# Moving the low half of the context split from GpSimd to VectorE in a two-word-precision attention stage

## The chip, the cores and the metric

One core of a Trainium2 chip. The metric is the device time of one execution in microseconds, the median of several runs. Engine names are those of the profile: PE (TensorE matmul), PEld (its weight loads), DVE (VectorE), ACT (ScalarE), POOL (GpSimd), SP (SyncE, which issues the DMAs here).

## The reference, cut to what matters

```python
x = x + xattn(layernorm(x), ctx_768, ...)   # x (2,512,512), ctx (2,8192,384), 16 heads of 32
    q = (x @ Wq + bq); k = (y @ Wk + bk); v = (y @ Wv + bv)
    attn = softmax(q k^T / sqrt(32)); out = attn @ v
    h = relu(out @ W1 + b1); return h @ W2 + b2
# then a mamba block with its feed-forward, and a quantised feed-forward with LoRA
...
```

The change lies in the cross-attention alone, in how the context `y` is split into a high and a low word so that keys and values come out of single-pass matmuls with nearly full float32 precision.

## The kernel before, in words

The attention stage takes the first three quarters of the time. The 8192 context rows of each of the 2 batches are cut into chunks of 1024 (16 chunks in all, 0 to 15); for each chunk the 16 heads are done in 4 groups of 4 heads. A group is 32 units (8 tiles of 128 keys by 4 heads), so a chunk is 128 units. I number the units of a chunk 0 to 127 and call that number the phase.

PE walks through steps `i`. Step `i` holds: the A matmul (line 1714), raw scores for the running maximum of a group 41 units ahead; the score matmul of unit u = i + 2 (line 1740); every eighth step a burst (16 or so value matmuls, line 1753, and every other time the row sums, line 1765); and a piece of side work, the projection of keys (K, line 1691) or values (V, line 1698) of the group two ahead. The side work reads the split context.

DVE reduces each A result to a maximum (`empty`, line 979, one per step). The A results go through two PSUM banks, so PE's A of step n + 2 waits for DVE's reduction of step n. Once in 32 steps DVE also forms the new maximum (`new_max`, lines 1012 to 1017), adds the outputs (line 999), and twice it makes the low word of the keys (`low_keys`, line 970). When the second half of a group's keys has its low word (phase 10, 42, 74 or 106), SP issues 12 DMAs that stack them (`stack_keys`, line 626) and behind them, in the same queue, the load of the next group's key weights `Wkg` (line 671), which the first K piece of the next group waits for.

ACT computes the exponentials (line 1439), and drains K and V (lines 1422, 1428). POOL adds four tiles of exponentials together before the row sums: runs of three adds (line 837), each over 128x2048 with both inputs in SBUF, with a rescale of the output sums (line 814) ahead of every second run. Run r adds tiles 4r to 4r + 3.

The context of a chunk lies in SBUF as `cT` (three slices f of 128 rows, 1024 columns, in two halves). ACT copies it to the rounded high word `cTh` (`high_context`, line 1394), and `cTl = cT - cTh` is written over `cT`. For the first chunk DVE makes the low words, f by f (line 948); for the other 15 POOL does, all three slices of a half in one 128x1536 subtraction (`low_context` in the POOL block, line 822). ACT makes the three high slices of a half in one go, at phase 34 for the first half and 58 for the second (`HIGH_AT`); POOL has the low word of the first half ahead of run 2 of a chunk, and that of the second behind the first add of run 3 (`LOW_AT`). These are for the chunk that comes next. Its first K piece, at step phase 51 minus 2, needs `cTl` of the first half; its second K unit, from phase 67, that of the second half.

In DVE's loop a step runs like this, and its order matters here:

```python
for i in range(STEPS):
    x_low = side_ends(i - 1)
    for x in work_at(i):
        empty(x)
    if x_low and x_low[0] == "K":
        low_keys(x_low)
```

Of the kernel before, what the change touches and what calls it, by code (L numbers as in the profile page):

```python
# [8 lines left out]
F32 = mybir.dt.float32  # L9

F32R = mybir.dt.float32r
ALU = mybir.AluOpType
# [4 lines left out]
NB = 2  # L17
# [6 lines left out]
KC = CD // P  # L24
# [3 lines left out]
NG = NH // HG  # L28
CH = 1024
NCH = SEQ // CH  # L30
MT = CH // P
# [29 lines left out]
UPG = HG * MT  # L61
# [23 lines left out]
KS = 3  # L85


HIGH_AT = {34: 0, 58: 1}


LOW_AT = {2: (0, 0), 3: (1, 2)}
P_SLOTS = 4
BURST = 2
BURSTS = NGT * MT // BURST
NSUM = 4
RUNS = NGT * MT // NSUM
CHUNK_RUNS = NG * MT // NSUM
ADDS = NSUM - 1
STEPS = (NGT - 1) * UPG + T_LAG + 2

# [42 lines left out]
    return x[0] != "Q" and pieces[-1] == PIECES[x[0]] - 1  # L143


def high_at(i):

    u = i + SB_AHEAD
    c, half = u // (NG * UPG) + 1, HIGH_AT.get(u % (NG * UPG))
    return [(c, half, f) for f in range(KC)] if half is not None and c < NB * NCH else []  # L150


def low_at(run, n):

    c = run // CHUNK_RUNS + 1
    half, at = LOW_AT.get(run % CHUNK_RUNS, (None, None))
    return (c, half) if at == n and c < NB * NCH else None


LEAD_SIDE, LEAD_WORK, LEAD_IN = lead_in()  # L160
# [17 lines left out]
def side_ends(i):  # L178

    part = side_at(i)  # L180
    return part[0] if part and last_piece(*part) else None
# [79 lines left out]
def emit(nc, t_in, out):  # L261
    with ExitStack() as ctx:
        def sem(name):
            return ctx.enter_context(nc.semaphore(name))

        def sb(name, shape, dt=F32, c=ctx):
            return c.enter_context(nc.sbuf_tensor(name, shape, dt))
# [25 lines left out]
        s_chi = [sem(f"s_chi{i}") for i in range(2)]  # L293
        s_clo = [sem(f"s_clo{i}") for i in range(2)]
# [78 lines left out]
        at = 0  # L373
# [31 lines left out]
        cTh = sb("cTh", [P, KC, CH], F32R, att)  # L405
        with ExitStack() as c:
            cT = sb("cT", [P, KC, CH], c=c)
        cTl = sb("cTl", [P, KC, CH], F32R, att)
# [102 lines left out]
        def barrier(eng, n):  # L511

            eng.drain().then_inc(s_bar, 1)
            eng.wait_ge(s_bar, 5 * (n + 1))
# [34 lines left out]
        def work_count(x):  # L549

            return WORK_POS[x] + 1

        def work_bank(x):

            return ps[:, WORK_POS[x] % WORK_BANKS, :]
# [235 lines left out]
        @block.gpsimd  # L791
        def _(pool):
            pool.memset(ident[:], 0.0).then_inc(s_ident, 1)
            pool.wait_ge(s_ident, 1)
            pool.affine_select(out=ident[:], in_=ident[:], compare_op=ALU.not_equal, fill=1.0, base=0,
                               pattern=[[-1, P]], channel_multiplier=1).then_inc(s_ident, 1)
            pool.memset(ones[:], 1.0).then_inc(s_ones, 1)
            pool.wait_ge(s_ones, 1)
            pool.wait_ge(s_norm[0], NT)
            pool.memset(Oacc[:], 0.0).then_inc(s_zero, 1)  # L800
            pool.wait_ge(s_zero, 1)
            for g in range(KS - 1):
                pool.memset(ks[3 * HD:SROWS, g * HG:(g + 1) * HG, :].bitcast(F32), 1.0).then_inc(s_ones, 1)
                pool.wait_ge(s_ones, g + 2)

            def rescale(of):

                pool.wait_ge(s_alpha, of + 1)
                if of >= NG:
                    pool.wait_ge(s_wfree, work_count(("D", of - NG)) + WORK_BANKS)  # L810
                if of // NG == NCH:
                    pool.wait_ge(s_osave, (of % NG + 1) * 16)
                r = slice(of % NG * HG * NT, (of % NG + 1) * HG * NT)
                pool.tensor_tensor(Oacc[:, r, :], Oacc[:, r, :],
                                   al[:].unsqueeze(2).broadcast_to([P, HG * NT, HE]),
                                   ALU.mult).then_inc(s_resc, 1)

            def low_context(c, i):

                part = slice(i * CH // 2, (i + 1) * CH // 2)  # L820
                pool.wait_ge(s_chi[i], (c + 1) * KC)
                pool.tensor_tensor(cTl[:, :, part], cT[:, :, part], cTh[:, :, part].bitcast(F32),
                                   ALU.subtract).then_inc(s_clo[i], KC)

            for run in range(RUNS):
                if low_at(run, 0):
                    low_context(*low_at(run, 0))
                if run * NSUM % MT == 0:
                    rescale(run * NSUM // MT)
                acc = psum[:, run % 2, :]  # L830
                if run >= 2:
                    pool.wait_ge(s_den, run - 1)
                for n in range(ADDS):
                    tile = NSUM * run + n + 1
                    pool.wait_ge(s_exp, HG * (tile + 1))
                    before = pf[:, (tile - 1) % P_SLOTS, :] if n == 0 else acc
                    pool.tensor_tensor(acc, before, pf[:, tile % P_SLOTS, :], ALU.add).then_inc(s_sum, 1)  # L837
                    pool.wait_ge(s_sum, run * ADDS + (n + 1))
                    if n == 0 and low_at(run, 2):
                        low_context(*low_at(run, 2))  # L840

            barrier(pool, 0)
            for i in range(2):
                pool.wait_ge(s_absmax, i + 1)
                pool.partition_all_reduce(qstat[:, i, 1:2], qstat[:, i, 0:1], P,  # L845
                                          bass.bass_isa.ReduceOp.max).then_inc(s_allmax, 1)

        @block.vector
        def _(dve):
# [124 lines left out]
            def empty(x):  # L974
                dve.wait_ge(s_work, work_count(x))
                src = work_bank(x)
                if x[0] == "A":
                    of, n = divmod(x[1], HG * A_UNITS)
                    dve.tensor_reduce(pm[:, n // BLK, n % BLK:n % BLK + 1], src, AX.X, ALU.max  # L979
                                      ).then_inc(s_wfree, 1)  # L980
                    if n == HG * A_UNITS - 1:
                        new_max(x, of)
                elif x[0] == "M":
                    rows = src[0:HG * NT, 0:P]
                    dve.tensor_copy(Th[:], rows).then_inc(s_mhalf, 1)
                    dve.wait_ge(s_mhalf, x[1] + 1)
                    dve.tensor_tensor(Tl[:], rows, Th[:].bitcast(F32), ALU.subtract
                                      ).then_inc(s_wfree, 1)
                else:
                    g = x[1] % NG  # L990
                    o = Oacc[:, g * HG * NT:(g + 1) * HG * NT, :].rearrange("p (j t) e -> p j t e", j=HG)
                    if x[0] == "T":
                        dve.wait_ge(s_resc, x[1] + 1)
                        o = o[:, :, :, 0:HD]
                        parts = src.rearrange("p (t j d) -> p j t d", t=NT, j=HG)
                    else:
                        o = o[:, :, :, HD]
                        parts = src.rearrange("p (t j d) -> p j t d", t=NT, j=HG)[:, :, :, 0]
                    dve.tensor_tensor(o, o, parts, ALU.add).then_inc(s_wfree, 1)
# [35 lines left out]
            for i in range(STEPS):  # L1035
                x_low = side_ends(i - 1)
                for x in work_at(i):
                    empty(x)
                if x_low and x_low[0] == "K":
                    low_keys(x_low)  # L1040

# [167 lines left out]
            for j in range(PAIRS):  # L1209
                slot = j % S_SLOTS  # L1210
                n = j // KD
# [161 lines left out]
        def _(act):  # L1373
# [16 lines left out]
            def high_context(c, i, f):  # L1390

                part = slice(i * CH // 2, (i + 1) * CH // 2)
                act.wait_ge(s_ctx[i], 16 * (c + 1))
                act.copy(cTh[:, f, part], cT[:, f, part]).then_inc(s_chi[i], 1)
# [64 lines left out]
            for i in range(STEPS):  # L1459
                side = side_ends(i - 1)  # L1460
                if side and side[0] == "K":
                    take_side(side)
                if i + SB_AHEAD < UNITS:
                    probabilities(i + SB_AHEAD)
                if side and side[0] == "V":
                    take_side(side)
                for part in high_at(i):
                    high_context(*part)
                if i % UPG == 1 and 1 <= i // UPG <= NGT:
                    take_out(i // UPG - 1)  # L1470
                if i % UPG == BURST * HG + 1 and 1 <= i // UPG <= NGT:
                    take_sums(i // UPG - 1)
                for x in work_at(i):
                    if x[0] == "M":
                        shrink(x[1])
# [135 lines left out]
            for j in range(PAIRS):  # L1611
                b, i = divmod(j, S_ALL)
# [5 lines left out]
                for s in range(S_STEP):  # L1618
                    n = S_STEP * q + s
# [466 lines left out]
```

## Time and profile before

| | |
|---|---|
| median of 3 runs | 3222.08 us (3217.79 to 3226.74) |
| the profiled execution | 3226.74 us, its span 3224.9 us |
| PE, DVE, ACT, POOL busy in the span | 3062.7, 2261.7, 1695.5, 1944.0 us |
| mean granted TensorE clock | 0.978 of full speed |

A row of a group of instructions reads: line, engine, operation, output <- inputs, shapes, count | busy us, mean ns | idle time of the engine ahead of them and what ended it. A row of the timeline reads: start us, duration us, engine, line, operation, tiles, count of instructions merged, and in brackets the idle time before it.

### The profile page before, as it was taken

The numbers are of one execution on the slowest core, as the hardware profiler recorded it, in microseconds if no ns is written. First come the engines' busy times: TensorE is split into PE (matmuls) and PEld (weight loads), VectorE is DVE, ScalarE is ACT, GpSimd is POOL, SyncE is SP. The second block draws the span as 40 slices with busy tenths as digits, with TensorE's granted clock in tenths as the row PEclk, the third lists the DMA queues.
The fourth block names the chain that finished last, engine by engine and source line by source line (L and its number), as shares of the span: only waits on it lengthen the run. The fifth ranks groups of instructions, "written<-read, shape, count | busy, mean of one in ns | idle before, by whom it ended". The sixth has DMA issues, their size and how long they took to land.

```text
span 3224.9 us, 41368 instructions
## 1 busy us (share of the span) xinstructions
PE 3062.7 (95%) x15384; PEld 1834.8 (57%) x15384; DVE 2261.7 (70%) x3635; ACT 1695.5 (53%) x2967; POOL 1944.0 (60%) x490
## 2 busy tenths in 40 slices
PE   7899999999999999999999999999979877799999
PEld 4566666666666666666666666666524333344477
DVE  7677777777777677777777777777726799995753
ACT  1566665666666566666666666666631546330121
POOL 1588887988888787888889788888850000000000
PEclk9999999999999999999999999999989988899999
DMA  5422232232223233232223222322131112124100
GB/s 154 120 50 70 65 80 60 60 74 70 70 50 80 64 93 90 62 83 59 70 55 90 60 60 67 77 70 50 45 125 51 40 52 105 52 79 158 66 14 17
DMA packets 100684, 230.14 MB, mean 71 GB/s; under 512 B 22850, under 2 KB 27970, under 8 KB 99234
## 3 DMA queue, kind: packets, MB, share of 16 engines
q1 hardware_dynamic: 100484, 227.49, 25.8%
q8 instruction: 123, 2.02, 0.3%
q14 instruction: 77, 0.63, 0.1%
HBM read 114.46 MB, written 8.06 MB: 38 GB/s over the span
## 4 chain that ended last, share of the span: by engine, by line
PE 82%; DVE 13%; issue 2%; ACT 1%; POOL 1%; DMA 1%; SPq 0%; ACTq 0%; DVEq 0%; POOLq 0%
PE ps L1753 15%; PE ps L1714 15%; PE ps L1740 12%; PE ps L1667 9%; PE ps L1698 9%; PE ps L1691 6%; DVE pm L979 6%; PE ps L1939 4%; PE ps L1765 3%; PE ps L1903 3%; PE ps L1919 2%; DVE bx L1215 1%; PE ps L1726 1%; PE ps L1722 1%; DVE bx L1161 1%
## 5 line engine op out<-in xcount | busy, mean ns | idle before, releaser
L979 DVE TENSOR_REDUCE pm<-ps 128x1 f32<-128x512 f32 x2048 | 1406.8, 691 | 653.4 <-PE ps L1714 580.8
L1439 ACT ACTIVATE pf<-ps 128x512 f32<-128x512 f32 x2048 | 1215.1, 600 | 809.6 <-PE ps L1740 735.0
L837 POOL TENSOR_TENSOR psum<-psum,pf 128x2048 f32<-128x2048 f32 x256 | 1176.5, 4596 | 140.0 <-ACT pf L1439 128.5
L1714 PE MATMUL ps<-ks,qs 96*128 96x512 f32 x2048 | 855.5, 418 | 26.3 <-DVE pm L979 24.1
L1740 PE MATMUL ps<-qs,ks 98*128 98x512 f32 x2048 | 815.7, 399 | 2.9 <-ACT pf L1439 2.7
L837 POOL TENSOR_TENSOR psum<-pf 128x2048 f32<-128x2048 f32 x128 | 585.9, 4577 | 212.8 <-ACT pf L1439 212.7
L1714 PEld LDWEIGHTS ps<-ks,qs 96*128 96x128 f32 x2048 | 387.7, 189 | 316.7 <-issue 213.1
L1753 PE MATMUL ps<-pf,V 128*32 128x512 f32 x4096 | 495.4, 601 | 0.0
L1740 PEld LDWEIGHTS ps<-qs,ks 98*128 98x128 f32 x2048 | 391.7, 191 | 51.4 <-ACT pf L1439 12.2
L845 POOL PARTITION_ALL_REDUCE qstat<-qstat x2 | 0.7, 365 | 643.5 <-DVE qstat L1251 643.5
L1691 PE MATMUL ps<-cTh,Wkg 128*128 128x512 f32 x732 | 296.4, 405 | 21.9 <-issue 18.7
L1753 PEld LDWEIGHTS ps<-pf,V 128*32 128x32 f32 x4096 | 107.1, 109 | 246.3 <-issue 175.4
L1698 PE MATMUL ps<-Wvl,cTh 128*128 128x256 f32 x768 | 228.1, 297 | 0.0
L1698 PE MATMUL ps<-Wvh,cTh 128*128 128x256 f32 x768 | 217.7, 283 | 0.0
L1698 PE MATMUL ps<-Wvh,cTl 128*128 128x256 f32 x768 | 216.8, 282 | 0.0
L1919 PE MATMUL ps<-bx,ident 128*128 128x512 f32 x256 | 145.1, 699 | 67.1 <-DVE bx L1221 67.1
L1691 PEld LDWEIGHTS ps<-cTh,Wkg 128*128 128x128 f32 x732 | 139.6, 191 | 78.2 <-issue 31.5
L1698 PEld LDWEIGHTS ps<-Wvh,cTh 128*128 128x128 f32 x768 | 146.0, 190 | 27.1
L1698 PEld LDWEIGHTS ps<-Wvl,cTh 128*128 128x128 f32 x768 | 146.2, 190 | 22.5
L1698 PEld LDWEIGHTS ps<-Wvh,cTl 128*128 128x128 f32 x768 | 146.0, 190 | 15.8
L1215 DVE TENSOR_TENSOR_SCAN bx<-dA,bx 128x512 f32<-128x512 f32 x128 | 149.4, 1209 | 0.1
L1691 PE MATMUL ps<-cTl,Wkg 128*128 128x512 f32 x366 | 145.5, 398 | 0.0
(212 smaller groups left out, 3099.2 us busy)
## 6 DMA issues: line engine op xcount, KB each, us to landing
ks<-KH SPq DMA_DIRECT2D x512, 128.0 KB, 2.4
ks<-KL SPq DMA_DIRECT2D x256, 128.0 KB, 2.4
cT<-in_ctxT SPq DMA_DIRECT2D x32, 768.0 KB, 5.0
Wkg<-wk_rows SPq DMA_DIRECT2D x61, 384.0 KB, 3.3
BC<-bc_rows SPq DMA_DIRECT2D x32, 512.0 KB, 4.8
ring<-in_ffn_w SPq DMA_DIRECT2D x16, 1024.0 KB, 5.4
wA<-in_W_fcT SPq DMA_DIRECT2D x4, 1024.0 KB, 10.0
wB<-in_W_projT SPq DMA_DIRECT2D x4, 1024.0 KB, 6.9
```

What stands on the lines that cost most here:

```text
L837: pool.tensor_tensor(acc, before, pf[:, tile % P_SLOTS, :], ALU.add).then_inc(s_sum, 1)
L979: dve.tensor_reduce(pm[:, n // BLK, n % BLK:n % BLK + 1], src, AX.X, ALU.max).then_inc(s_wfree, 1)
L1215: last = dve.tensor_tensor_scan(bx[:, slot, s, :], dA[:, slot, s, :], bx[:, slot, s, :], 0.0, ALU.mult, ALU.add)
L1439: act.activation(pf[:, tile % P_SLOTS, j * NTOK:(j + 1) * NTOK], ps[:, S_BANK + u % S_BANKS, :], ACT.Exp, scale=SCALE).then_inc(s_exp, 1)
L1667: last = pe.matmul(bank(w)[0:m, 0:rhs.free_size()], lhsT, rhs, start=(i == 0), stop=(i == len(pairs) - 1))
L1691: last = pe.matmul(dst, w[term == 2], (cTh, cTl)[term == 1][:, f, half], start=(n == 0), stop=(n == TERMS - 1))
L1698: last = pe.matmul(dst[:, m * 2 * P:(m + 1) * 2 * P], (cTh, cTl)[term == 2][:, f, t * P:(t + 1) * P], (Wvh, Wvl)[term == 1][:, f, pair], s ...
L1714: last = pe.matmul(dst, qs[0:3 * HD, h, t * P:(t + 1) * P], ks[0:3 * HD, keys_of(of, j), i * 512:(i + 1) * 512], start=True, stop=True)
L1740: pe.matmul(ps[:, S_BANK + u % S_BANKS, :], ks[0:SROWS, keys_of(g, j), m * P:(m + 1) * P], qs[0:SROWS, h, :], start=True, stop=True).then_ ...
L1753: last = pe.matmul(ps[j * HD:(j + 1) * HD, O_BANK, :], V[:, g // 2 % 2, m, at:at + HD], pf[:, tile % P_SLOTS, j * NTOK:(j + 1) * NTOK], st ...
L1919: last = pe.matmul(bank(w), ident[:], bx[:, j % S_SLOTS, s, :], start=(q == 0 and s == 0), stop=(q == S_PER - 1 and s == S_STEP - 1))
L1939: pe.matmul(bank(x), lhsT, rhs, start=(i == 0), stop=False)
```

## The change: what it does

The high and the low words of chunks 1 to 15 are made slice by slice at phases listed in one table, `SPLIT_AT`. POOL's `low_context`, the function that the diff takes out, is gone; DVE makes all low words, as 6 subtractions of 128x512 per chunk with the function it already had (wait for the high word of that slice, subtract, signal 1 instead of 3). They stand between `empty` and `low_keys` in DVE's step. ACT's copies stay on ACT; one slice of each half moves from phase 34 to 42 and from 58 to 60.

```diff
-HIGH_AT = {34: 0, 58: 1}
-LOW_AT = {2: (0, 0), 3: (1, 2)}
+SPLIT_AT = {"hi": {34: [(0, 0), (0, 1)], 42: [(0, 2)], 58: [(1, 0), (1, 1)], 60: [(1, 2)]},
+            "lo": {42: [(0, 0)], 50: [(0, 1), (0, 2)], 66: [(1, 0), (1, 1)], 68: [(1, 2)]}}
...
-def high_at(i):
+def splits_at(part, i):
     u = i + SB_AHEAD
-    c, half = u // (NG * UPG) + 1, HIGH_AT.get(u % (NG * UPG))
-    return [(c, half, f) for f in range(KC)] if half is not None and c < NB * NCH else []
+    c = u // (NG * UPG) + 1
+    return [(c, h, f) for h, f in SPLIT_AT[part].get(u % (NG * UPG), []) if c < NB * NCH]
...
-            def low_context(c, i):
-                part = slice(i * CH // 2, (i + 1) * CH // 2)
-                pool.wait_ge(s_chi[i], (c + 1) * KC)
-                pool.tensor_tensor(cTl[:, :, part], cT[:, :, part], cTh[:, :, part].bitcast(F32),
-                                   ALU.subtract).then_inc(s_clo[i], KC)
             for run in range(RUNS):
-                if low_at(run, 0):
-                    low_context(*low_at(run, 0))
...
-                    if n == 0 and low_at(run, 2):
-                        low_context(*low_at(run, 2))
...
                 for x in work_at(i):
                     empty(x)
+                for part in splits_at("lo", i):
+                    low_context(*part)
                 if x_low and x_low[0] == "K":
                     low_keys(x_low)
...
-                for part in high_at(i):
+                for part in splits_at("hi", i):
                     high_context(*part)
```

## Rows read from the trace of the kernel before

**Rows 1.** Windows: us; busy (count) of PE, PEld, DVE, ACT, POOL; granted clock; DMA

```profile
300.00:2200.00 1900.00, 1865.26 (x10962) 1183.97 (x10964) 1345.66 (x2283) 1199.51 (x2148) 1609.18 (x399) 1.00 0.28 69
```

**Rows 2.** Groups of instructions of DVE and POOL, shapes kept apart

```profile
L979 DVE TENSOR_REDUCE pm<-ps 128x1 f32<-128x512 f32 x2048 | 1406.8, 691 | 653.4 <-PE ps L1714 580.8
L1013 DVE TENSOR_TENSOR mn<-mc,m_run 128x16 f32<-128x16 f32 x64 | 11.2, 175 | 2.2
L1015 DVE TENSOR_TENSOR dm<-m_run,mn 128x16 f32<-128x16 f32 x64 | 10.7, 168 | 0.0
...
L837 POOL TENSOR_TENSOR psum<-psum,pf 128x2048 f32<-128x2048 f32 x256 | 1176.5, 4596 | 140.0 <-ACT pf L1439 128.5
L822 POOL TENSOR_TENSOR cTl<-cT,cTh 128x1536 fp32r<-128x1536 f32 x30 | 104.8, 3495 | 4.0 <-POOL psum L837 0.2
```

**Rows 3.** All that touches tile cTl: duration ns min/median/max, first and last start

```profile
L822 POOL TENSOR_TENSOR cTl<-cT,cTh x30: 3480/3496/3513, 141.6 to 2174.7; 128x1536 fp32r<-128x1536 f32 x30
...
L948 DVE TENSOR_TENSOR cTl<-cT,cTh x6: 683/684/691, 17.2 to 23.1; 128x512 fp32r<-128x512 f32 x6
```

**Rows 4.** Timeline of DVE: phase 34 of chunk 5, then its phases 98 to 114

```profile
855.40 2.10 DVE L979 TENSOR_REDUCE pm<-ps 128x1 f32<-128x512 f32 x3 [1.83 <-PE ps L1714]
...
922.36 3.07 DVE L979 TENSOR_REDUCE pm<-ps 128x1 f32<-128x512 f32 x4
927.26 2.80 DVE L979 TENSOR_REDUCE pm<-ps 128x1 f32<-128x512 f32 x4 [1.83 <-PE ps L1714]
...
932.64 0.69 DVE L979 TENSOR_REDUCE pm<-ps 128x1 f32<-128x512 f32 x1 [0.24 <-PE ps L1714]
933.25 0.74 DVE L970 SCALAR_TENSOR_TENSOR KL<-ps,cols,KH 128x512 fp32r<-128x512 f32 x1
936.02 2.94 DVE L979 TENSOR_REDUCE pm<-ps 128x1 f32<-128x512 f32 x4 [2.02 <-PE ps L1714]
...
940.89 2.34 DVE L979 TENSOR_REDUCE pm<-ps 128x1 f32<-128x512 f32 x3 [0.28 <-PE ps L1714]
945.07 0.69 DVE L979 TENSOR_REDUCE pm<-ps 128x1 f32<-128x512 f32 x1 [1.83 <-PE ps L1714]
```

**Rows 5.** Timeline of POOL in the same stretch

```profile
920.28 9.28 POOL L837 TENSOR_TENSOR psum<-psum,pf 128x2048 f32<-128x2048 f32 x2 [1.82 <-ACT pf L1439]
929.64 1.08 POOL L814 TENSOR_TENSOR Oacc<-Oacc,al 128x528 f32<-128x528 f32 x1
931.28 4.59 POOL L837 TENSOR_TENSOR psum<-pf 128x2048 f32<-128x2048 f32 x1 [0.57 <-ACT pf L1439]
936.99 9.26 POOL L837 TENSOR_TENSOR psum<-psum,pf 128x2048 f32<-128x2048 f32 x2 [1.12 <-ACT pf L1439]
```

**Rows 6.** Timeline at a new maximum: DVE, POOL and PE

```profile
1018.38 2.10 DVE L979 TENSOR_REDUCE pm<-ps 128x1 f32<-128x512 f32 x3
...
1020.73 0.17 DVE L1013 TENSOR_TENSOR mn<-mc,m_run 128x16 f32<-128x16 f32 x1
...
1021.44 0.69 DVE L979 TENSOR_REDUCE pm<-ps 128x1 f32<-128x512 f32 x1
...
1011.43 9.28 POOL L837 TENSOR_TENSOR psum<-psum,pf 128x2048 f32<-128x2048 f32 x2
1021.72 4.58 POOL L837 TENSOR_TENSOR psum<-pf 128x2048 f32<-128x2048 f32 x1 [1.01 <-ACT pf L1439]
...
1022.18 0.50 PE L1714 MATMUL ps<-ks,qs 96*128 96x512 f32 x1 [0.34 <-DVE pm L979]
```

**Rows 7.** Timeline around phases 42 to 51 of chunk 5: DVE, SP queue, PE

```profile
861.38 0.74 DVE L970 SCALAR_TENSOR_TENSOR KL<-ps,cols,KH 128x512 fp32r<-128x512 f32 x1
...
862.15 0.53 SPq L626 DMA_DIRECT2D ks<-KH  x1
...
869.70 1.69 SPq L671 DMA_DIRECT2D Wkg<-wk_rows  x1
...
874.13 0.47 PE L1691 MATMUL ps<-cTh,Wkg 128*128 128x512 f32 x1 [0.70 <-issue]
```

**Rows 8.** Tile Wkg: its loads, from issue to landing

```profile
DMA to landing us min/median/max: 3.0/3.3/5.0
```

**Rows 9.** Timeline of PE after its two longest idle times in this stage

```profile
1090.87 0.48 PE L1691 MATMUL ps<-cTh,Wkg 128*128 128x512 f32 x1 [1.43 <-issue]
...
1091.92 0.63 PE L1714 MATMUL ps<-ks,qs 96*128 96x512 f32 x1
...
1094.48 0.63 PE L1691 MATMUL ps<-cTl,Wkg 128*128 128x512 f32 x1
1094.91 0.55 PE L1714 MATMUL ps<-ks,qs 96*128 96x512 f32 x1
...
1380.84 0.47 PE L1691 MATMUL ps<-cTh,Wkg 128*128 128x512 f32 x1 [1.13 <-issue]
1381.15 0.40 PE L1714 MATMUL ps<-ks,qs 96*128 96x512 f32 x1
1381.38 0.40 PE L1740 MATMUL ps<-qs,ks 98*128 98x512 f32 x1
```

**Rows 10.** Windows around the first of them, columns as in rows 1

```profile
1085.00:1090.00 5.00, 4.44 (x30) 2.06 (x28) 2.77 (x4) 2.79 (x5) 4.92 (x2) 1.00 0.61 149
1090.00:1095.00 5.00, 4.13 (x12) 3.27 (x13) 2.43 (x5) 1.86 (x4) 0.40 (x1) 0.68 0.04 14
```

More of the change, by code:

```diff
@@ L96 @@
 RUNS = NGT * MT // NSUM
-CHUNK_RUNS = NG * MT // NSUM
 ADDS = NSUM - 1
@@ L143, in last_piece @@
     return x[0] != "Q" and pieces[-1] == PIECES[x[0]] - 1
-def high_at(i):
+def splits_at(part, i):
     u = i + SB_AHEAD
-    c, half = u // (NG * UPG) + 1, HIGH_AT.get(u % (NG * UPG))
-    return [(c, half, f) for f in range(KC)] if half is not None and c < NB * NCH else []
[L153 to L157, printed above, removed]
+    c = u // (NG * UPG) + 1
+    return [(c, h, f) for h, f in SPLIT_AT[part].get(u % (NG * UPG), []) if c < NB * NCH]
 LEAD_SIDE, LEAD_WORK, LEAD_IN = lead_in()
```

## The prediction

> **What bounds the kernel now.** I read the views in this order: the page's shares, the windows of the attention stage, the groups by line, then the timelines of DVE, POOL, SP and PE at the phases the change touches. Between 300 and 2200 us PE is busy for 1865.3 of 1900 us at full clock [rows 1], so the stage runs at PE's pace and holds 34.7 us of PE idle time. DVE is busy for 71% and POOL for 85% of it. DVE's 2048 reductions cost 691 ns each, and most of its idle time waits for PE's A matmul [rows 2].
>
> The shares hide a rhythm. In a stretch with K side work a step is three 512-column matmuls, spaced 0.23 us (1381.15 and 1381.38) [rows 9], so 0.70 us, and DVE's reduction takes 0.69: there both engines are full, and DVE's only cover is its lead in the two PSUM banks. Once in eight steps PE makes its burst and DVE idles for 1.83 us (phases 98 and 114), or 2.68 us where `low_keys` of 0.74 runs inside it (phase 106: the reduction ends at 933.33, the next starts at 936.02) [rows 4]. The lead I take from a new maximum: it puts 0.96 us between two reductions (1020.48 to 1021.44), and PE then idles for 0.34 [rows 6]. So DVE may be 0.62 us late.
>
> A second narrow path runs through SP. The low word of the keys ends at 862.12, the twelve stacking DMAs take until 869.70, when `Wkg` is issued, and its load takes 3.3 us in the median; the first K piece comes 11.1 us after the low word where nothing waits, and 12.0 us here, with PE idle for 0.70 [rows 7, 8]. 7.6 + 3.3 = 10.9, so this path has about 0.2 us to spare.
>
> **What is removed.** 30 POOL subtractions of 3495 ns, 104.8 us [rows 2, 3]. No PE or ACT instruction is shown waiting for them. Their removal is worth nothing on PE directly: what hides them are POOL's own pauses, such as the 1.82 us ahead of 920.28 [rows 5]. ACT's copies are the same in number; at phase 34, where three go in a row, the burst leaves DVE idle for 1.83 us, as at 98, where there is none (855.40 and 927.26) [rows 4], so splitting them is worth nothing either.
>
> **What is added.** 90 subtractions of 128x512 on DVE at 684 ns [rows 3], 61.6 us, six per chunk in 15 chunks. Five of six fall at phases 42, 50 and 66, which are burst steps. By their own length they fit: 1.37 us for a pair in 1.83, and 0.68 + 0.74 at 42 in the 2.68 plus the 0.74 that the 2.68 contains. The sixth, at 68, is in a full stretch: 0.68 against a lead of 0.62.
>
> But they read two SBUF tensors while POOL's adds do too, and no row shows a DVE subtraction meeting an add. The only DVE operations of that kind in the stage are lines 1013 and 1015, 64 each. I compared every one of the 128 with POOL's instructions: none overlaps one. One starts at 1020.73, and the add before it ends at 1011.43 + 9.28 = 1020.71 [rows 6]. So the wait is unknown, and I bound it: nothing below; above, the rest of the add in flight, as an exclusive right to one of the two operand paths would make it. I take the upper end. Of the two ends it is the one that the missing overlaps don't contradict, and it is a mechanism with a known length, since adds are 4.6 us and back to back within a run.
>
> The Trainium skill speaks against the change here: "SBUF — State Buffer", section "Who interferes with whom", says that a DVE instruction with two SBUF inputs contends with a GpSimd instruction that reads SBUF, and that whoever issues second is blocked until the first is done. No row here shows it, and by that page alone the added operations would wait for the adds; without it they would cost little.
>
> The upper end, per chunk. Without its subtractions POOL stands at phases 42, 50, 66 as it does now at 106, 114, 98 (the same place in its 32-step rhythm) [rows 4, 5]:
> - Phase 42 (as 106). The add ends at 935.87, 2.54 us after the reduction. Then 0.68 and `low_keys` 0.74: the next reduction can start at 3.96 instead of 2.68, 1.28 late. Less the lead of 0.62: **0.66 us**.
> - Queued behind it is `low_keys`, now 2.54 + 0.68 = 3.22 us late, and behind that SP's stacking and `Wkg`. PE itself is 0.66 late, the path spares 0.2: the first K piece at phase 51 idles PE for **2.4 us**. This covers the pair at 50: the add ends 3.02 us after the reduction (946.25 against 943.23), less the 0.66; 2.36 + 1.37 = 3.73 against 1.83, less 0.62, is 1.3, under 2.4.
> - Phase 66 (as 98). The add ends at 929.56, 4.13 us after the reduction at 925.43. After the first subtraction POOL's rescale of 1.08 is next in line, then the second: 4.13 + 0.68 + 1.08 + 0.68 = 6.57 against 1.83, 4.74 late, less 0.62: **4.1 us**. The K unit of the second half waits for the same operations, so it adds nothing.
> - Phase 68: 0.68 without lead, hidden if PE runs slowly just then.
> - PE's clock. After 1.43 us idle seven matmuls came at intervals of 0.43 us instead of 0.23, the granted clock of that window was 0.68, so it had fallen to the lower level; after 1.13 us idle it stayed full [rows 9, 10]. Price 7 x 0.195 = 1.4, with the edges 1.5 us. Both the 2.4 and the 4.1 are longer than 1.43: **3.0 us**.
>
> Sum 0.66 + 2.4 + 4.1 + 3.0 = 10.2 us per chunk, times 15: 153 us. On the profiled execution 3226.7 + 153 = 3380; this execution is 4.7 us above the median of the runs, so against that median **3375 us**. Own bounds of this case: without the clock's part and without the rescale in between, but with 0.68 at phase 68, 0.66 + 2.4 + 3.05 + 0.68 = 6.8, 102 us, 3324. If a whole add slips in between the pair at 66 instead of the rescale (+3.5) and the operation at 68 meets an add too (up to 4.6), 18.3 per chunk, 274 us, 3496; I take 3460, as both at full price is unlikely.
>
> **The rivals.**
> 1. *Nothing waits for POOL.* For it: lines 1013 and 1015 have 2.2 and 0.0 us of idle time ahead of 64 executions each [rows 2], so neither ever stood waiting; against it, that none of them ever had an add to wait for. Then `low_keys` at phase 42 is 0.68 late, less 0.2, so 0.5 us at the K piece, and phase 68 costs 0.06 (0.1 with its waits): 0.6 x 15 = 9 us, **3231 us**, 3222 to 3246.
> 2. *POOL's relief wins (the other sign).* Place: POOL's runs 2 and 3, which now finish 3.5 us later than others. If PE's bursts or ACT's exponentials stand behind a late add somewhere, that goes away. Its ceiling is all PE idle of the stage, 34.7 us in 1900 [rows 1], of which much is the `Wkg` path (0.70 at 874.13, 1.43 at 1090.87) and the new maxima (0.34 each), which stay. Half of it would be 20 us over the stage, **3202 us**. It decides only if nothing waits for POOL and it exceeds the 0.6 us per chunk of rival 1. Against it: no wait for line 822 is shown but POOL's own.
> 3. *Waiting, but hidden.* DVE waits as in my forecast, but the lead is larger than 0.62, so that only the `Wkg` path (2.4, and 1.5 for the clock) shows with half of phase 66: 6 us per chunk, 90 us, 3312. I count it with the forecast's low end.
>
> **How the numbers follow.** Forecast with rival 3: 0.75. Rival 1: 0.17. Rival 2: 0.08. The forecast's own range is 3310 to 3470. As a quarter of the chance lies elsewhere, the range reaches down over most of rival 1: 3224 to 3460; outside stay rival 2, a third of rival 1, and 0.05 above. About 0.3%, 10 us, is what a measurement of this kernel can tell from no change. Rival 1 lies on that edge: of its 0.17, 0.10 is within and 0.07 slower. Faster 0.08, same 0.10, slower 0.82.
>
> **What the profile after would show.** Right: line 948 with 96 executions, those at phases 42 and 66 either longer than 0.69 us or starting after a gap that ends with a POOL add; the two of a pair apart by a rescale at 66; `Wkg` loads of every fourth group landing about 3 us later after the previous key unit; PE idle for over 2 us ahead of line 1691 and of line 1714 once each per chunk, with matmuls at 0.43 us after; a granted clock visibly under 1.00 in the windows of the stage; POOL some 100 us less busy. Wrong: line 948 at 684 ns all through with overlaps of POOL's adds, and a span near that of before; or DVE keeping its operand path over back-to-back instructions and across POOL's short gaps, which would move the price at phase 66 down to 3.1.

## The result, and the profile after

The changed kernel takes 3360.79 us in the median of 4 runs (3353.80 to 3362.16), before 3221.09 us on the same chip: ratio 1.0428, 95% interval 1.0407 to 1.0448. It is 139.7 us slower; 153 were forecast. The span of the profiled execution is 3360.6 us. In one of the experiments below, half_high_at_58, a fourth execution took 6028 us; its numbers are those of the other three.

Lines moved up by 9 to 20: 979 is now 959, 948 is 928, 970 is 950, 1714 is 1696, 1691 is 1673, 1698 is 1680, 837 is 819, 814 is 805. The window of the attention stage, columns as in [rows 1]:

```profile
300.00:2200.00 1900.00, 1800.67 (x10295) 1139.08 (x10288) 1422.27 (x2221) 1124.37 (x2013) 1424.70 (x348) 0.97 0.26 66
```

PE is busy for 64.6 us less of the same 1900, has done 667 matmuls fewer in them, and the mean granted clock is 0.97 instead of 1.00. The groups of DVE, beside [rows 2, 3]:

```profile
L959 DVE TENSOR_REDUCE pm<-ps 128x1 f32<-128x512 f32 x2048 | 1404.6, 690 | 605.5 <-PE ps L1696 533.5
L928 DVE TENSOR_TENSOR cTl<-cT,cTh 128x512 fp32r<-128x512 f32 x96 | 200.8, 2119 | 0.0
```

```profile
L928 DVE TENSOR_TENSOR cTl<-cT,cTh x96: 673/1559/4693, 17.3 to 2319.8; 128x512 fp32r<-128x512 f32 x96
```

The subtractions take 2119 ns in the mean instead of 684; the view by tile (second fence: shortest, median and longest in ns) gives 673 ns for the shortest and 4693 for the longest. All the waiting is inside their durations (idle time before them is 0.0): what one sees in this trace is an operation that is too long, with no releaser named. To see what it waited for, DVE has to be laid beside POOL. Phases 42 to 51 of chunk 4, DVE, then POOL, then SP:

```profile
754.74 0.69 DVE L959 TENSOR_REDUCE pm<-ps 128x1 f32<-128x512 f32 x1 [0.24 <-PE ps L1696]
755.35 3.15 DVE L928 TENSOR_TENSOR cTl<-cT,cTh 128x512 fp32r<-128x512 f32 x1
758.43 0.74 DVE L950 SCALAR_TENSOR_TENSOR KL<-ps,cols,KH 128x512 fp32r<-128x512 f32 x1
...
766.44 3.11 DVE L928 TENSOR_TENSOR cTl<-cT,cTh 128x512 fp32r<-128x512 f32 x2
```

```profile
753.37 4.58 POOL L819 TENSOR_TENSOR psum<-pf 128x2048 f32<-128x2048 f32 x1 [0.59 <-ACT pf L1421]
759.09 9.30 POOL L819 TENSOR_TENSOR psum<-psum,pf 128x2048 f32<-128x2048 f32 x2 [1.14 <-ACT pf L1421]
```

```profile
759.19 0.53 SPq L617 DMA_DIRECT2D ks<-KH  x1
...
766.77 0.58 SPq L662 DMA_DIRECT2D Wkg<-wk_rows  x1
```

The add ends at 757.95, the subtraction at 758.50, 0.55 us later. The pair at 50 begins at 766.44 and the add ends at 768.39; the first of the pair ends at 768.95 and the second takes 0.68, since POOL then pauses. (The timeline merges the pair into one row; its two operations have their own records.) Behind the waiting subtraction stands `low_keys`, behind that SP's twelve DMAs and `Wkg`. PE in the same stretch:

```profile
759.22 0.39 PE L1680 MATMUL ps<-Wvh,cTh 128*128 128x256 f32 x1 [0.91 <-DVE KL L950]
...
770.13 0.47 PE L1673 MATMUL ps<-cTh,Wkg 128*128 128x512 f32 x1 [1.57 <-issue]
770.91 0.40 PE L1673 MATMUL ps<-cTl,Wkg 128*128 128x512 f32 x1
```

Phase 66 of the same chunk, DVE, POOL, PE:

```profile
785.72 6.17 DVE L928 TENSOR_TENSOR cTl<-cT,cTh 128x512 fp32r<-128x512 f32 x2
791.81 1.27 DVE L959 TENSOR_REDUCE pm<-ps 128x1 f32<-128x512 f32 x2
793.01 0.67 DVE L928 TENSOR_TENSOR cTl<-cT,cTh 128x512 fp32r<-128x512 f32 x1
```

```profile
780.62 9.24 POOL L819 TENSOR_TENSOR psum<-psum,pf 128x2048 f32<-128x2048 f32 x2 [1.83 <-ACT pf L1421]
789.94 1.40 POOL L805 TENSOR_TENSOR Oacc<-Oacc,al 128x528 f32<-128x528 f32 x1
```

```profile
790.56 0.77 PE L1673 MATMUL ps<-cTh,Wkg 128*128 128x512 f32 x1 [2.72 <-DVE cTl L928]
791.12 0.63 PE L1696 MATMUL ps<-ks,qs 96*128 96x512 f32 x1
...
796.55 0.63 PE L1673 MATMUL ps<-cTh,Wkg 128*128 128x512 f32 x1
796.98 0.57 PE L1696 MATMUL ps<-ks,qs 96*128 96x512 f32 x1
```

The pair lasts 6.17 us: the first, 4.69 us long, waits for the rest of the add, the second, 1.56 us long, for the rescale in between. The rescale itself takes 1.40 us instead of the 1.08 of [rows 5]; it was issued while the first subtraction still ran, until 790.41. The pair ends 6.09 us after the reduction (785.80); 6.57 were forecast. PE idles for 2.72 us and then runs at matmuls of 0.63 us. The windows around both stalls:

```profile
770.00:775.00 5.00, 4.55 (x18) 3.44 (x19) 4.08 (x11) 2.99 (x5) 0.78 (x1) 1.00 0.37 124
790.00:795.00 5.00, 4.44 (x10) 3.14 (x11) 4.63 (x7) 1.19 (x2) 1.34 (x1) 0.55 0.00 0
795.00:800.00 5.00, 5.00 (x23) 3.44 (x25) 3.19 (x6) 3.28 (x6) 2.47 (x1) 0.77 0.00 0
```

A table by phase I worked out from the starts of the score matmuls (line 1740 before, 1722 after): the time from each to the next, the median over chunks 1 to 14, summed over eight phases. It is the most useful view for a kernel this periodic.

| phases | before, us | after, us | difference | foreseen |
|---|---|---|---|---|
| 40 to 47 | 9.89 | 11.07 | +1.18 | +0.66 |
| 48 to 55 | 8.02 | 10.88 | +2.86 | +2.4, clock +1.5 |
| 56 to 63 | 9.51 | 8.92 | -0.59 | 0 |
| 64 to 71 | 8.32 | 13.90 | +5.58 | +4.1, clock +1.5 |
| all 128 | 142.04 | 151.18 | +9.14 | +10.2 |

Fifteen times 9.14 is 137 us, of 139.7 measured.

### The profile page after: what moved, and what is told of

Same layout as the page of the kernel before. It is cut to its first block, busy times and chain, and to the rows that moved or that the text cites. A ratio compares the mean times of both kernels' runs of the same rounds, so it can differ in the third digit from the quotient of the medians.

```text
span 3360.6 us, 41415 instructions
## 1 busy us (share of the span) xinstructions
PE 3117.8 (93%) x15384; PEld 1865.5 (56%) x15384; DVE 2447.1 (73%) x3725; ACT 1696.6 (50%) x2967; POOL 1845.7 (55%) x460
## 4 chain that ended last, share of the span: by engine, by line
PE 77%; DVE 17%; issue 3%; POOL 1%; ACT 1%; DMA 1%; SPq 1%; DVEq 0%; ACTq 0%; POOLq 0%
PE ps L1696 15%; PE ps L1735 12%; PE ps L1722 12%; PE ps L1649 9%; PE ps L1680 8%; PE ps L1673 6%; DVE pm L959 6%; DVE cTl L928 4%; PE ps L1921 3%; PE ps L1885 3%; PE ps L1747 3%; PE ps L1901 2%; DVE bx L1197 1%; PE ps L1708 1%; POOL psum L819 1%
## 5 line engine op out<-in xcount | busy, mean ns | idle before, releaser
L1696 PE MATMUL ps<-ks,qs 96*128 96x512 f32 x2048 | 874.9, 427 | 30.9 <-DVE pm L959 27.7
L1722 PE MATMUL ps<-qs,ks 98*128 98x512 f32 x2048 | 832.9, 408 | 2.9 <-ACT pf L1421 2.7
L1696 PEld LDWEIGHTS ps<-ks,qs 96*128 96x128 f32 x2048 | 398.7, 195 | 330.9 <-issue 213.5
L1722 PEld LDWEIGHTS ps<-qs,ks 98*128 98x128 f32 x2048 | 402.6, 197 | 54.3 <-ACT pf L1421 12.2
L1673 PE MATMUL ps<-cTh,Wkg 128*128 128x512 f32 x732 | 311.5, 426 | 83.6 <-issue 41.3
L1673 PEld LDWEIGHTS ps<-cTh,Wkg 128*128 128x128 f32 x732 | 148.9, 203 | 146.1 <-issue 105.2
L928 DVE TENSOR_TENSOR cTl<-cT,cTh 128x512 fp32r<-128x512 f32 x96 | 200.8, 2119 | 0.0
L1673 PE MATMUL ps<-cTl,Wkg 128*128 128x512 f32 x366 | 153.2, 419 | 0.0
## 6 DMA issues: line engine op xcount, KB each, us to landing
wA<-in_W_fcT SPq DMA_DIRECT2D x4, 1024.0 KB, 10.2
```

The lines of the kernel that those rows point to most:

```text
L928: dve.tensor_tensor(cTl[:, f, part], cT[:, f, part], cTh[:, f, part].bitcast(F32), ALU.subtract).then_inc(s_clo[i], 1)
L1673: last = pe.matmul(dst, w[term == 2], (cTh, cTl)[term == 1][:, f, half], start=(n == 0), stop=(n == TERMS - 1))
L1696: last = pe.matmul(dst, qs[0:3 * HD, h, t * P:(t + 1) * P], ks[0:3 * HD, keys_of(of, j), i * 512:(i + 1) * 512], start=True, stop=True)
L1722: pe.matmul(ps[:, S_BANK + u % S_BANKS, :], ks[0:SROWS, keys_of(g, j), m * P:(m + 1) * P], qs[0:SROWS, h, :], start=True, stop=True).then_ ...
```

## The experiments

Times are medians; each ratio is to the kernel before, measured beside it (3220.5 to 3221.3 us), with its 95% interval.

**One input, no fast form.**

```diff
-                dve.tensor_tensor(cTl[:, f, part], cT[:, f, part], cTh[:, f, part].bitcast(F32),
-                                  ALU.subtract).then_inc(s_clo[i], 1)
...
+                else:
+                    dve.tensor_reduce(cTl[:, f, part], cTh[:, f, part].bitcast(F32).unsqueeze(2), AX.X,
+                                      ALU.max).then_inc(s_clo[i], 1)
```

The chunks above 0 take the `else`, a maximum over a length of one, which is a copy. This kernel leaves out the low words of chunks 1 to 15.

> The changed kernel, but for chunks 1 to 15 the 90 subtractions on DVE are maxima over a length of one (a copy of the high word): same places, same 128x512 output, one SBUF input instead of two; the low words are not computed. If an operation with two SBUF inputs waits for POOL's adds (my theory), these have about 0.69 us each without exception, chunks fall from 151 to about 143 us, and the time is that of rival 1, 3225 to 3240 us. If the cost is that of any added work on DVE at these places, or of the new order of ACT's copies, it stays near 3360 us.

3229.34 us (3223.74 to 3233.49), ratio 1.0024 (1.0015 to 1.0033). The 90 operations:

```profile
L932 DVE TENSOR_REDUCE cTl<-cTh x90: 673/676/678, 143.2 to 2184.9; 128x512 fp32r<-128x512 f32 x90
```

At phase 66 of a chunk, DVE and POOL:

```profile
601.68 1.27 DVE L932 TENSOR_REDUCE cTl<-cTh 128x512 fp32r<-128x512 f32 x2
```

```profile
596.58 9.29 POOL L819 TENSOR_TENSOR psum<-psum,pf 128x2048 f32<-128x2048 f32 x2 [1.84 <-ACT pf L1425]
```

The pair lies wholly inside POOL's adds (596.58 to 605.87) and is not held up. So with the same places and the same output, but one input less, 131 us of the 140 are gone. What is left, 9 us (5 to 11 by the interval), agrees with the 9 us of rival 1. The table by phase puts 0.43 of it at phase 51, 1.21 us against 0.78 (0.5 foreseen, `low_keys` 0.68 us late), and 0.14 at 70.

**One input, fast form.**

```diff
-                dve.tensor_tensor(cTl[:, f, part], cT[:, f, part], cTh[:, f, part].bitcast(F32),
-                                  ALU.subtract).then_inc(s_clo[i], 1)
...
+                else:
+                    dve.tensor_scalar(cTl[:, f, part], cT[:, f, part], 0.0, None, ALU.mult
+                                      ).then_inc(s_clo[i], 1)
```

This one writes zeros in place of the low words of chunks 1 to 15, so it leaves them out too.

> The same with a multiplication by a constant from SBUF to SBUF (one input) in place of the subtraction; the low words are not computed. Such an operation took 546 ns at 128x512 in the trace of before (line 898), against 691 for others, so it may use both operand paths. If it does and so waits for POOL's adds too: durations up to 4.6 us and 3350 to 3365 us. If only a second tensor input waits: 0.55 us each and 3222 to 3235 us.

3345.23 us (3340.14 to 3348.05), ratio 1.0378 (1.0361 to 1.0395), 5 us below the range for a wait and far above the other one.

```profile
L932 DVE TENSOR_SCALAR cTl<-cT x90: 406/1859/4446, 145.7 to 2303.3; 128x512 fp32r<-128x512 f32 x90
```

Unhindered it takes 406 ns, three fifths of a subtraction, and still its longest takes 4.4 us. So the number of inputs is not the rule. The Trainium skill has a rule that fits, in "SBUF — State Buffer", section "Who interferes with whom": operations such as `tensor_scalar` and copies can contend with GpSimd when they run in a two-port mode, and `tensor_reduce` on trn2 never does. All three of these runs agree (4693, 4446 and 678 ns for the longest).

Two tensor inputs alone are not the rule either, and the kernel before could have shown that. DVE's additions of outputs read one tensor in SBUF and one in PSUM, and this one stands inside the add at 936.99 of [rows 5]:

```profile
938.99 0.69 DVE L999 TENSOR_TENSOR Oacc<-Oacc,ps 128x512 f32<-128x512 f32 x1
```

Of the 64 of this shape 62 lie wholly inside an add of POOL's, and none takes over 690 ns.

**POOL's adds in halves.**

```diff
-                    pool.tensor_tensor(acc, before, pf[:, tile % P_SLOTS, :], ALU.add).then_inc(s_sum, 1)
+                    for h in range(2):
+                        part = slice(h * HG * NTOK // 2, (h + 1) * HG * NTOK // 2)
+                        last = pool.tensor_tensor(acc[:, part], before[:, part], pf[:, tile % P_SLOTS, part], ALU.add)
+                    last.then_inc(s_sum, 1)
```

> The changed kernel with each of POOL's adds of 128x2048 made as two of 128x1024, nothing left out. If DVE waits for the instruction in flight, it now waits for at most 2.3 us, and of a pair the second waits for the next half: the subtraction at phase 42 ends about 1.0 us after the reduction (3.1 now), the first of the pair at 66 after 2.5 (4.6 now), the pair as a whole after 5.5 (6.1 now). Worked out by the terms of the prediction about 7 us per chunk, 3310 to 3335 us. If DVE waited for a whole run of adds or for something else of POOL's, or merely shared its bandwidth, the time stays at 3360 or rises by the overhead of 384 more instructions on POOL.

3326.36 us (3323.62 to 3330.59), ratio 1.0324 (1.0309 to 1.0340): within the range. The longest subtraction takes 2867 ns instead of 4693. At phase 42 it takes 0.97 instead of 3.17 us in the median; the pair at 66, and POOL there:

```profile
625.66 5.44 DVE L931 TENSOR_TENSOR cTl<-cT,cTh 128x512 fp32r<-128x512 f32 x2
```

```profile
622.92 7.63 POOL L821 TENSOR_TENSOR psum<-psum,pf 128x1024 f32<-128x1024 f32 x3
```

So DVE waits for the one instruction in flight. And POOL gets its turn: of this pair, 2.67 us and 2.85 us long, the second waited for the other half of the add.

**No low words at all.**

```diff
-                for part in splits_at("lo", i):
-                    low_context(*part)
...
```

The part of the edit that is not shown makes PE multiply `cTh` in place of `cTl` for chunks 1 to 15, and wait for the high word. This kernel, too, leaves out their low words.

> The changed kernel without any low word for chunks 1 to 15: neither POOL nor DVE makes it, and PE multiplies the high word in its place (same matmuls, same number). It shows what POOL's relief and the new order of ACT's copies are worth by themselves. My theory: nothing, 3221 us within 5 us. Rival 2 of the prediction: about 20 us less than before, 3202 us.

3222.58 us (3218.09 to 3225.87), ratio 1.0005 (0.9995 to 1.0014). Relief for POOL and splitting ACT's copies are worth nothing when nobody waits for them. Rival 2 falls.

**Half on each engine.**

```diff
-            "lo": {42: [(0, 0)], 50: [(0, 1), (0, 2)], 66: [(1, 0), (1, 1)], 68: [(1, 2)]}}
+            "lo": {42: [(0, 0)], 50: [(0, 1), (0, 2)]}}
...
+                    if n == 0 and run % CHUNK_RUNS == 3 and run // CHUNK_RUNS + 1 < NB * NCH:
+                        low_context(run // CHUNK_RUNS + 1, 1)
```

POOL makes the low word of the second half behind the first add of run 3, as before, but ACT keeps the order of the changed kernel.

> The changed kernel with only the first half's low words on DVE (phases 42 and 50); those of the second half go back to POOL, behind the first add of run 3. If each place has its own price, as measured in the step lengths of the changed kernel (about 3.4 us per chunk at phases 42 to 56 and 5.6 at 66 to 71), this is 15 x 3.4 = 52 us slower than before: 3270 to 3282 us. If the loss were one of DVE's total load, it would be half of the 140, 3290 us; if it came from POOL having lost its work, nearer to 3221.

3339.86 us (3327.71 to 3352.57), ratio 1.0370 (1.0344 to 1.0396). A miss by about 60 us, and a telling one. Phases 40 to 47 cost what they did (+1.20 us in the table by phase), 48 to 55 less (+1.79 instead of +2.86, as PE's clock fell there in only 3 of 14 chunks), 64 to 71 nothing. But phase 88, in 9 of the 15 chunks that prepare a next one, holds a stall that neither kernel had. DVE, POOL, PE there:

```profile
653.39 0.72 DVE L1003 TENSOR_TENSOR mn<-mc,m_run 128x16 f32<-128x16 f32 x1
...
654.43 4.47 DVE L1007 COPY m_run<-mn 128x16 f32<-128x16 f32 x1
658.94 1.29 DVE L969 TENSOR_REDUCE pm<-ps 128x1 f32<-128x512 f32 x2
```

```profile
644.82 9.26 POOL L827 TENSOR_TENSOR psum<-psum,pf 128x2048 f32<-128x2048 f32 x2
654.38 4.50 POOL L827 TENSOR_TENSOR psum<-pf 128x2048 f32<-128x2048 f32 x1 [0.30 <-ACT pf L1431]
```

```profile
659.68 0.80 PE L1706 MATMUL ps<-ks,qs 96*128 96x512 f32 x1 [5.18 <-DVE pm L969]
```

In the kernel before, lines 1013 and 1015 of the new maximum take 0.17 us each [rows 2], and so does the copy, which the prediction, looking for operations with two inputs, had left aside:

```profile
L1017 DVE COPY m_run<-mn x64: 174/175/176, 84.1 to 2345.7; 128x16 f32<-128x16 f32 x64
```

Here a copy of 16 numbers per partition stood 4.3 us behind an add. POOL was late because its low word waited for the high slice that now comes at phase 60 (300 to 2200 us: total, times, longest):

```profile
POOL cTl L814 <- ACT cTh L1386: 39.1, 13, 3.2
```

**The same with the three high slices at 58.**

```diff
-SPLIT_AT = {"hi": {34: [(0, 0), (0, 1)], 42: [(0, 2)], 58: [(1, 0), (1, 1)], 60: [(1, 2)]},
+SPLIT_AT = {"hi": {34: [(0, 0), (0, 1)], 42: [(0, 2)], 58: [(1, 0), (1, 1), (1, 2)]},
```

> The kernel of half_on_each with ACT's three high slices of the second half all at phase 58, as in the kernel before. In half_on_each PE stood still for 5.2 us at phase 88 of every other chunk: POOL's low word waited up to 3.2 us for the slice at 60, its run of adds ended late, and DVE's new maximum (128x16 operations on SBUF) met an add: line 1003 took 0.72 us and line 1007, a copy, 4.47. If that is why it missed, POOL is on time again, the stall at 88 is gone and only the first half's price is left, 15 x 3.4 us: 3268 to 3282 us. If the stall comes from having the low words on both engines, it stays at 3340.

3278.34 us (3276.19 to 3283.28), ratio 1.0182 (1.0162 to 1.0203). Lines 1003 and 1007 are back at 175 ns in the mean, phase 88 at 1.30 us. The first half's price is now alone: 57 us over the kernel before, 3.8 per chunk (3.4 expected). So the first half costs 57 us and, by difference, the second half 82.5.

**The kernel before with ACT's order of the changed kernel alone.**

```diff
-HIGH_AT = {34: 0, 58: 1}
+HIGH_AT = {34: [(0, 0), (0, 1)], 42: [(0, 2)], 58: [(1, 0), (1, 1)], 60: [(1, 2)]}
...
```

> The kernel before with the changed kernel's order of ACT's copies alone; POOL still makes the low words and now waits for the slices at 42 and 60. By the same mechanism POOL's subtraction starts some 4 us later, its run of adds ends behind the start of DVE's new maximum (before, in every fourth group the add ended 0.01 to 1.0 us ahead of line 1013), and the copy of 128x16 waits for the next add: one stall of about 5 us and its clock in many chunks, 3280 to 3340 us. If only large operations or those of the low word wait, 3221.

3442.57 us (3439.15 to 3445.76), ratio 1.0688 (1.0672 to 1.0704): slower than the change itself, and 100 us beyond what I had expected. Two rows of the groups and two of the waits (300 to 2200 us: total, times, longest):

```profile
L1015 DVE TENSOR_TENSOR dm<-m_run,mn 128x16 f32<-128x16 f32 x64 | 75.3, 1177 | 0.0
L1013 DVE TENSOR_TENSOR mn<-mc,m_run 128x16 f32<-128x16 f32 x64 | 71.8, 1122 | 2.2
```

```profile
POOL cTl L822 <- ACT cTh L1394: 185.9, 25, 11.3
PE ps L1714 <- DVE pm L979: 137.5, 48, 8.6
```

DVE and POOL at phase 56 of a chunk:

```profile
634.82 3.95 DVE L1013 TENSOR_TENSOR mn<-mc,m_run 128x16 f32<-128x16 f32 x1
...
638.89 4.47 DVE L1015 TENSOR_TENSOR dm<-m_run,mn 128x16 f32<-128x16 f32 x1
```

```profile
629.53 9.20 POOL L837 TENSOR_TENSOR psum<-psum,pf 128x2048 f32<-128x2048 f32 x2
638.81 4.52 POOL L837 TENSOR_TENSOR psum<-pf 128x2048 f32<-128x2048 f32 x1
```

The mechanism is the one expected, but it strikes at phase 56, in all 15 chunks, as well as at 88, in 9 of them. At 56 PE stands still for up to 8.6 us, since the maximum's operations wait for two adds in turn, POOL taking its turn between them. I had counted one stall of 5 us in many chunks.

**The keys' low word ahead of the context's.**

```diff
+                if x_low and x_low[0] == "K":
+                    low_keys(x_low)
                 for part in splits_at("lo", i):
                     low_context(*part)
-                if x_low and x_low[0] == "K":
-                    low_keys(x_low)
```

> The changed kernel with low_keys ahead of the low words in DVE's step, so that at phase 42 the keys' low word no longer stands behind a waiting subtraction. Nothing left out. The wait itself stays (to 2.5 us after the reduction), but SP and the key weights are on time. By the terms: phase 43 costs nothing (0.5 us late, under the lead), and phases 50 to 56 cost the pair's own lateness, 3.0 + 1.4 - 1.8 - 0.6 = 1.9 us, with the clock's part at most 3.4: 3338 to 3360 us. If low_keys standing in the queue is not what costs at 43 and 51, the step lengths there stay at 1.9 and 2.6 us and the time at 3361.

3342.27 us (3338.24 to 3348.03), ratio 1.0378 (1.0364 to 1.0392). Phase 43 is back at 0.71 us (1.89 in the changed kernel), phase 51 at 0.71 (2.56); the pair's own lateness shows a step later (2.72 against 0.71). So `low_keys` in the queue was what cost at 43 and 51, and taking it out of there uncovers what it had covered.

**The key weights' load ahead of the stacking DMAs.**

```diff
+                if g > 0 and g + SIDE_AHEAD < NGT:
+                    side_freed(sp, ("K", g + SIDE_AHEAD, 1))
+                    if g + SIDE_AHEAD + 1 < NGT:
+                        sp.dma_start(Wkg[:].bitcast(F32), wk_rows[(g + SIDE_AHEAD + 1) % NG]).then_inc(s_wkg, 16)
                 if g + SIDE_AHEAD < NGT:
                     stack_keys(g + SIDE_AHEAD)
...
-                if g + SIDE_AHEAD + 1 < NGT:
+                if g == 0:
                     sp.dma_start(Wkg[:].bitcast(F32), wk_rows[(g + SIDE_AHEAD + 1) % NG]).then_inc(s_wkg, 16)
```

> The changed kernel with the load of the key weights issued ahead of the twelve stacking DMAs instead of behind them. If the idle time at phase 51 is the path from low_keys over SP to Wkg, it goes and only the pair at 50 is left there (about 0.8 us): 1.5 us less per chunk, and the gaps of the other groups (about 14 us in all) go too: 3315 to 3335 us. If phase 51 waits for the subtractions at 50 themselves, only those 14 us go: about 3347 us.

3321.59 us (3320.11 to 3322.30), ratio 1.0312 (1.0297 to 1.0328): 39 us off the changed kernel, as expected. Phase 51 is at 0.71 us. By the medians of the table by phase a chunk takes 150.18 us instead of 151.18, which is 15 of the 39 us; most of the rest are the same load's waits in other groups, which the kernel before has too, as the next run shows. The same move in the kernel before:

> The kernel before with the same move of the load. Its trace has 24 idle times of 0.05 to 1.43 us at the first K piece of a group, 15.4 us in all, and 1.5 us of clock behind the longest: 3204 us, 3201 to 3210. If the K piece waits for something else there, 3221.

3202.63 us (3198.44 to 3204.76), ratio 0.9941 (0.9928 to 0.9953): 18.6 us faster than the kernel before, and so faster than both kernels. Its window, beside [rows 1]:

```profile
300.00:2200.00 1900.00, 1879.12 (x11089) 1198.25 (x11092) 1359.99 (x2306) 1214.13 (x2171) 1624.30 (x403) 1.00 0.27 69
```

PE's idle time falls from 34.7 to 20.9 us; of what is left 18.2 us are A matmuls waiting for DVE, mostly the 0.34 us at each new maximum.

## Why the prediction held, point by point

- **DVE waits for the add in flight, by the upper bound**: shown. Operations with one input in its place (one_input_reduce) take 131 of 140 us away, and halving the add nearly halves the longest wait. This was the step on which all depended, and no row of before could decide it. That not one of 128 such operations had met an add did not speak against it; that the upper end of the bound was the true one, no row had shown.
- **Phase 42, 0.66 us**: mis-sized, 1.18 measured. The subtraction ended 3.1 us after the reduction (3.22 forecast) and the next reduction began 3.66 us after it (3.96 forecast), which less the usual 2.68 and the lead of 0.62 would have left about 0.4. But PE did not get that far: the first V matmul of that step needs the side bank that `low_keys` empties (0.91 us, `<-DVE KL L950`). I had followed `low_keys` into SP's queue and not to the bank it frees.
- **Phase 51, 2.4 us through SP to `Wkg`**: the path is as described (after_wkg_first removes it), 1.85 us measured (2.56 - 0.71, the step without any wait). The two errors are one: what PE lost earlier at 43 it did not lose again; 0.66 + 2.4 = 3.06 forecast, 1.18 + 1.85 = 3.03 measured.
- **The pair at 50 hidden beneath it**: right; it appears as soon as the cover is gone (keys_ahead_of_low).
- **Phase 66, 4.1 us and 1.5 of clock**: 5.58 measured for 5.6, with the rescale between the pair. That the sum fits so closely is partly luck. The pair ended 6.09 us after the reduction, not 6.57, and with that the forecast's own formula gives 3.6 instead of 4.1; so about 1.9 is left for the clock instead of 1.5. Nor did PE stand where the profile was to show it. It was to idle for over 2 us ahead of the A matmul; it idled for 2.72 ahead of the K piece, in every chunk, and for at most 0.82 ahead of the A matmul. The K unit needs the first subtraction, and this stopped PE before DVE's late reductions did. As both waits end with the same pair, the forecast that they do not add up held.
- **PE's clock, 1.5 us twice**: at 66 it fell in each of the chunks 1 to 14 (granted clock 0.55 in the window shown). At 51 it fell in only 9 of the 14, and phases 53 and 54 are 1.08 us longer in the median. The forecast took the 1.43 us of [rows 9] as if every longer idle time ended the same way. But at 51 the idle times after which the clock fell were 1.40 to 2.88 us, and those after which it stayed full 1.33 to 1.80, and in half_on_each it stayed full (1.00 in the windows from 2115 to 2130) even here:

```profile
2120.45 0.47 PE L1683 MATMUL ps<-cTh,Wkg 128*128 128x512 f32 x1 [2.69 <-issue]
```

- **Not foreseen: -0.59 us at phase 56**. While PE is slow DVE catches up, so the stall of the new maximum that follows is gone. The chunks bear this out one by one: in the 9 where the clock fell, step 56 takes 0.70 us, or 1.15 in one of them, and in the other 5 it takes 1.30, as in the kernel before. With the smaller clock term this is nearly all of the difference between 10.2 and 9.14 us per chunk.
- **ACT's new order worth nothing**: right for the changed kernel (no_low), but only because POOL no longer waits for it. In the kernel before, the same edit costs 221 us. I had asked what the moved copies hide behind, not who waits for the slice that comes later.
- **POOL's relief worth nothing**: right (no_low).

Left open: why PE's clock falls after some of these idle times and not after others as long, and in what order POOL and DVE are served when both wait; at the places shown here they took turns.

## What to carry to other kernels

Before work goes to DVE beside a busy POOL, ask of each operation whether it reads two SBUF tensors or is a copy or `tensor_scalar` from SBUF to SBUF, like the one of 406 ns here: if so, add to its price the rest of the POOL instruction in flight, and look at what stands behind it in DVE's queue, down to SP's queue and the PSUM bank it frees. Small operations pay the same as large ones, so anything that shifts POOL by a few microseconds can put a 0.2 us copy behind a 4.6 us add. And in a periodic kernel compare step lengths by phase: they name the place of every microsecond.

## What the runs showed of the hardware that I had not expected

- DVE's wait for a POOL instruction is recorded inside the duration of the waiting operation (673 to 4693 ns for one shape), with no idle time and no releaser.
- A copy of 128x16 was held up for 4.3 us, as long as an operation of 128x512.
- Two tensor inputs did not wait as long as one of them lay in PSUM: 62 additions of 128x512 ran inside POOL's adds at 686 to 690 ns.
- PE's clock stayed full after 2.69 us of idle time (half_on_each) and fell after 1.40 at the same phase (the changed kernel).
- An order of ACT's copies that costs nothing in one kernel costs 6.9% in the other, without ACT's or PE's work changing.
